# First slab of a fused two-layer block: sums of x taken pair by pair, casts and a quarter of the normalisation on Pool, the root written for VectorE first

## What was changed

Pool takes the bf16 casts of slabs 0 and 1 from VectorE. `stats(0)` runs pair by pair, the mean's two matmuls and then the mean square's two for each. For slab 0 ScalarE copies the mean to SBUF and squares the copy; Pool subtracts and multiplies the last two chunks (6 and 7), VectorE the other six. The root is written twice, to bank 5 for VectorE and then to SBUF for Pool. H's chunks are written and used in the order 0, 1, 2, 3, 6, 7, 4, 5, and VectorE's list for slab 0 is interleaved anew with the weight halves, in that same order. Some counts and banks follow.

```diff
+FIRST_CHUNKS = [0, 1, 2, 3, 6, 7, 4, 5]
 def half_bank(n):
-    return ([0, 1, 2, 3, 6, 7, 2, 3] + [6, 7, 4, 5] * 2 + [4, 5, 6, 7] * 4)[n]
+    return ([0, 1, 2, 3, 6, 7, 1, 2] + [6, 7, 4, 5] * 2 + [4, 5, 6, 7] * 4)[n]
...
 # pool_program
+    def cast_quarter(i, k):
+        e.wait_ge((c.sXQ if i else c.sXP)[k], 16)
+        e.tensor_copy(out=hs(c, i, 2 * k, 2), in_=xs(c, i, 2 * k, 2)).then_inc(c.sXK, 1)
+
+    for k in range(4):
+        cast_quarter(0, k)
+    part = three(c.TT[:, 3072:4096], 2)
+    e.wait_ge(c.sLM, 1)
+    e.tensor_tensor(out=part, in0=three(xs(c, 0, 6, 2), 2), in1=over(ln_small(c, 0, 1), 2), op=ALU.subtract
+                    ).then_inc(c.sPU, 1)
+    e.wait_ge(c.sLP, 1)
+    e.wait_ge(c.sPU, 1)
+    e.tensor_tensor(out=three(stage_d(c, 0, 6, 2), 2), in0=part, in1=over(ln_small(c, 0, 2), 2), op=ALU.mult
+                    ).then_inc(c.sPU, 1)
+    for k in range(4):
+        cast_quarter(1, k)
...
 # pe_program, stats
+        if i == 0:
+            for k in range(4):
+                e.wait_ge(c.sXK, k + 1)
+                for g in (2 * k, 2 * k + 1):
+                    mm = e.matmul(bank(c, bm), c.OM[:, :], hs(c, s, g, 1), start=(g == 0), stop=(g == NCH - 1))
+                if k == 3:
+                    mm.then_inc(c.sSTM, 1)
+                e.wait_ge(c.sSQ, k + 1)
+                for g in (2 * k, 2 * k + 1):
+                    mm = e.matmul(bank(c, b2), c.OM[:, :], ys(c, s, g, 1), start=(g == 0), stop=(g == NCH - 1))
+            mm.then_inc(c.sST, 1)
+            return
...
 # pe_program, first_half
-            for g in range(NCH):
+            for m, g in enumerate(FIRST_CHUNKS if i == 0 else range(NCH)):
                 if j == 0 and fo == 0:
-                    e.wait_ge(c.sHA, 8 * s + g + 1)
+                    e.wait_ge(c.sHA, 8 * s + m + 1)
                     if s == 0:
-                        e.wait_ge(c.sDH, g + 1)
+                        e.wait_ge(c.sDH, m + 1)
...
 # act_program, ln_a
-        e.activation(out=a, in_=bank(c, ln_banks(i)[0]), func=AF.Square).then_inc(c.sLA, 1)
+        mean = bank(c, ln_banks(i)[0])
+        if i == 0:
+            mean = ln_small(c, 0, 1)
+            e.copy(out=mean, in_=bank(c, 4)).then_inc(c.sLM, 1)
+            e.wait_ge(c.sLM, 1)
+        e.activation(out=a, in_=mean, func=AF.Square).then_inc(c.sLA, 1)
...
-        e.activation(out=rr, in_=rr, func=AF.Exp, scale=-0.5).then_inc(c.sLA, 1)
+        e.activation(out=rr, in_=ln, func=AF.Exp, scale=-0.5).then_inc(c.sLA, 1)
+        if i == 0:
+            e.wait_ge(c.sLA, la(i, 3))
+            e.activation(out=ln, in_=ln, func=AF.Exp, scale=-0.5).then_inc(c.sLP, 1)
...
 # dve_program
     split()
-    xb(0)
-    for n in range(5):
-        dh(n)
-    ln0_norm(0)
-    for n in range(5, 8):
-        dh(n)
-    xb(1)
-    for n in range(8, 16):
+    dh(0)
+    dh(1)
+    ln0_sub(0, 0)
+    d1(0)
+    ln0_sub(0, 1)
+    dh(2)
+    ln0_d(0, 0)
+    ln0_d(0, 1)
+    dh(3)
+    ln0_sub(0, 2)
+    ln0_d(0, 2)
+    for n in (6, 7, 4, 5, 8, 9, 10, 11, 12, 13, 14, 15):
         dh(n)
```

More of the change, by code:

```diff
@@ L30 @@
 SEMS = [
-    "sCON", "sME", "sCS", "sSS", "sSL", "sSX", "sDH",
+    "sCON", "sME", "sCS", "sSS", "sSL", "sSX", "sDH", "sXK", "sLM", "sLP", "sPU",
     "sXP0", "sXP1", "sXP2", "sXP3", "sXQ0", "sXQ1", "sXQ2", "sXQ3", "sX2", "sX3",
@@ L322, in ln_small, with ln_rr, sb, ud @@
     return c.LN[:, o:o + 512]
+def ln_rr(c, i):
+    return bank(c, 5) if i == 0 else ln_small(c, i, 2)
+FIRST_CHUNKS = [0, 1, 2, 3, 6, 7, 4, 5]
+def sb(i, k):
+    return 4 * i + k + (i == 0)
+def ud(i, k):
+    return 4 * i + k + (i == 0)
 def ln_banks(i):
@@ L404, in stage_d @@
 def stage_d(c, i, g, n=1):
-    o = 2048 * i + W * (g % 4)
+    o = 2048 * i + W * (g % 4) if i or g < 6 else 4096 + W * (g - 6)
     return c.YF[:, o:o + W * n]
@@ L606, in stats @@
         bm, b2 = ln_banks(i)
-        if 2 <= i < 4:
+        if i == 0:
[10 more added lines that the diff above has]
+            return
+        if i == 1:
+            e.wait_ge(c.sXK, 8)
+        elif i < 4:
             e.wait_ge(c.sXC, i - 1)
         else:
-            e.wait_ge(c.sXB, 4 * i + 4 if i < 2 else i + 5)
-        e.wait_ge(c.sSQ, 4 * i + 4 if i < 2 else i + 7)
+            e.wait_ge(c.sXB, i - 3)
+        e.wait_ge(c.sSQ, 8 if i == 1 else i + 7)
         if i >= 6:
@@ L614, in stats @@
         elif i >= 4:
-            e.wait_ge(c.sSB, 4 * (i - 1))
+            e.wait_ge(c.sSB, sb(i - 2, 3))
         elif i >= 1:
@@ L629, in scale @@
             e.wait_ge(c.sSL, 1)
-        before = {6: 3, 7: 4, 8: 5, 9: 6, 12: 9, 13: 10, 14: 11, 15: 12, 16: 15, 17: 16}
+        before = {6: 2, 7: 3, 8: 7, 9: 8, 12: 9, 13: 10, 14: 11, 15: 12, 16: 15, 17: 16}
         if n >= 20:
@@ L634, in scale @@
             e.wait_ge(c.sDH, before[n])
-        elif n in (10, 11, 18, 19):
-            e.wait_ge(c.sSB, 4 if n < 16 else 8)
+        elif n == 10:
+            e.wait_ge(c.sSB, sb(0, 2))
+        elif n == 11:
+            e.wait_ge(c.sUD, ud(0, 2))
+        elif n in (18, 19):
+            e.wait_ge(c.sSB, sb(1, 3))
         r, h = n % 8 + 8 * (n // 16), n // 8 % 2
@@ L668, in first_half @@
                 e.wait_ge(c.sDH, 16)
-            for g in range(NCH):
+            for m, g in enumerate(FIRST_CHUNKS if i == 0 else range(NCH)):
                 if j == 0 and fo == 0:
-                    e.wait_ge(c.sHA, 8 * s + g + 1)
+                    e.wait_ge(c.sHA, 8 * s + m + 1)
                     if s == 0:
-                        e.wait_ge(c.sDH, g + 1)
+                        e.wait_ge(c.sDH, m + 1)
                 mm = e.matmul(bank(c, i % 4), c.W1B[:, 1024 * g + 128 * fo:1024 * g + 128 * (fo + 1)],
-                              hs(c, s, g, 1), start=(g == 0), stop=(g == NCH - 1))
+                              hs(c, s, g, 1), start=(m == 0), stop=(m == NCH - 1))
             mm.then_inc(c.sMT, 1)
@@ L915, in ln_a @@
     def ln_a(i):
-        a, rr = ln_small(c, i, 0), ln_small(c, i, 2)
+        a, rr = ln_small(c, i, 0), ln_rr(c, i)
         e.wait_ge(c.sSTM, i + 1)
         if i >= 2:
-            e.wait_ge(c.sUD, 4 * (i - 1))
-        e.activation(out=a, in_=bank(c, ln_banks(i)[0]), func=AF.Square).then_inc(c.sLA, 1)
+            e.wait_ge(c.sUD, ud(i - 2, 3))
+        mean = bank(c, ln_banks(i)[0])
[4 more added lines that the diff above has]
+        e.activation(out=a, in_=mean, func=AF.Square).then_inc(c.sLA, 1)
         if i == 1:
@@ L925, in ln_a @@
         e.wait_ge(c.sD1, i + 1)
-        e.activation(out=rr, in_=a, func=AF.Ln, scale=1.0 + EPS, bias=con(c, c.KE2)).then_inc(c.sLA, 1)
+        ln = ln_small(c, i, 2)
+        e.activation(out=ln, in_=a, func=AF.Ln, scale=1.0 + EPS, bias=con(c, c.KE2)).then_inc(c.sLA, 1)
         e.wait_ge(c.sLA, la(i, 2))
-        e.activation(out=rr, in_=rr, func=AF.Exp, scale=-0.5).then_inc(c.sLA, 1)
+        e.activation(out=rr, in_=ln, func=AF.Exp, scale=-0.5).then_inc(c.sLA, 1)
+        if i == 0:
+            e.wait_ge(c.sLA, la(i, 3))
+            e.activation(out=ln, in_=ln, func=AF.Exp, scale=-0.5).then_inc(c.sLP, 1)
     def ln_rs(i):
@@ L955, in ln_h @@
     def ln_h(i, g):
-        e.wait_ge(c.sUD, 4 * i + g // 2 + 1)
+        if i == 0 and g >= 6:
+            e.wait_ge(c.sPU, 2)
+        else:
+            e.wait_ge(c.sUD, ud(i, g // 2))
         e.activation(out=hs(c, i, g, 1), in_=stage_d(c, i, g), func=AF.Identity,
@@ L970, in act_program @@
     ln_a(0)
-    for g in range(NCH):
+    for g in FIRST_CHUNKS:
         ln_h(0, g)
@@ L1099, in xb @@
         s = i % 4
[L1100 to L1104, removed]
         e.wait_ge(c.sED, 96 + 8 * (s + 1))
@@ L1149, in ln0_sub @@
         if k == 0:
-            e.wait_ge(c.sLA, la(i, 1))
+            if i == 0:
+                e.wait_ge(c.sLM, 1)
+            else:
+                e.wait_ge(c.sLA, la(i, 1))
             if i == 1:
@@ L1160, in ln0_d @@
         e.wait_ge(c.sLA, la(i, 3))
-        e.wait_ge(c.sSB, 4 * i + k + 1)
+        e.wait_ge(c.sSB, sb(i, k))
         if k >= 2:
@@ L1164, in ln0_d @@
         e.tensor_tensor(out=three(stage_d(c, i, 2 * k, 2), 2), in0=three(tt(c, i)[:, o:o + 1024], 2),
-                        in1=over(ln_small(c, i, 2), 2), op=ALU.mult).then_inc(c.sUD, 1)
+                        in1=over(ln_rr(c, i), 2), op=ALU.mult).then_inc(c.sUD, 1)
     def ln0_xn(i, g):
@@ L1169, in ln0_xn @@
         e.wait_ge(c.sLA, la(i, 5))
-        e.wait_ge(c.sSB, 4 * i + g // 2 + 1)
+        if i == 0 and g >= 6:
+            e.wait_ge(c.sPU, 1)
+        else:
+            e.wait_ge(c.sSB, sb(i, g // 2))
         e.scalar_tensor_tensor(out=t, in0=t, scalar=1.0, in1=ln_small(c, i, 1), op0=ALU.mult, op1=ALU.mult,
```

## The computation

```python
xn = _layernorm(x, axis=-1)
x = x + _L0_attn_ref(xn, ...) + _L0_ffn_ref(xn, ...)

def _L0_ffn_ref(x, ...):                     # x here is xn
    residual = x
    mu = jnp.mean(x, axis=-1, keepdims=True)
    var = jnp.mean(jnp.square(x - mu), axis=-1, keepdims=True)
    h = (x - mu) * jax.lax.rsqrt(var + EPS) * ln_gamma + ln_beta
    hf = h.reshape(-1, H)
    w1 = _dequant(fc1_q, fc1_scales, G)      # (q - 128) * scale
    y = hf @ w1 + fc1_bias
    y = jax.nn.silu(y)
    w2 = _dequant(fc2_q, fc2_scales, G)
    z = y @ w2 + fc2_bias
    return residual + 0.5 * z.reshape(residual.shape)
```

## The kernel as it stood

| | us |
|---|---|
| median of 3 runs | 1421.42 |
| lowest and highest | 1417.72, 1421.64 |
| the profiled execution's own time | 1421.33 |
| its span on the slowest core (core 5) | 1419.7 |
| spans of the eight cores | 1408.5 to 1419.7 |
| PE busy (share of the span) | 1372.9 (97%) |
| DVE busy | 651.5 (46%) |
| ACT busy | 600.7 (42%) |
| POOL busy | 146.0 (10%) |

### One profiled run, no edit

How to read it: one execution, slowest core, us unless ns; L and a number is a source line. 1 busy time by engine, 2 the same in 40 slices (tenths; PEclk the granted TensorE clock), 3 DMA queues, 4 the chain that set the end, 5 groups by cost and what they waited for, 6 DMA issues and landing times.

```text
span 1419.7 us, 22305 instructions; the slowest of 8 cores (1408.5 to 1419.7 us)
## 1 busy us (share of the span) xinstructions
PE 1372.9 (97%) x8096; PEld 565.5 (40%) x8096; DVE 651.5 (46%) x1009; ACT 600.7 (42%) x669; POOL 146.0 (10%) x240
## 2 busy tenths in 40 slices
PE   4998899999999999999999999999999999989999
PEld 1343344444444444444433333333333333323333
DVE  7888522531552696232667225542244411343214
ACT  5675032032023233333256555545555455444451
POOL 0000000000000003540122001220012200112000
PEclk8999999999999999999999999999999999999999
DMA  9413996674742537750577227972178721687412
GB/s 263 157 60 70 244 273 143 176 185 109 226 134 52 171 101 227 252 193 1 105 106 110 54 90 145 154 106 58 53 158 156 107 64 45 149 186 105 76 51 75
DMA packets 64490, 184.09 MB, mean 130 GB/s; under 512 B 7408, under 2 KB 7536, under 8 KB 60800
## 3 DMA queue, kind: packets, MB, share of 16 engines
q0 software_dynamic: 29792, 73.41, 29.6%
q1 hardware_dynamic: 34592, 109.24, 25.0%
HBM read 214.08 MB, written 20.97 MB: 166 GB/s over the span
## 4 chain that ended last, share of the span: by engine, by line
PE 88%; DMA 4%; DVE 3%; issue 2%; ACT 2%; SPq 0%; DVEq 0%; ACTq 0%; POOLq 0%
PE PS L817 18%; PE PS L802 16%; PE PS L674 14%; PE PS L702 13%; PE PS L772 8%; PE PS L853 5%; PE PS L834 5%; PE PS L766 4%; PE PS L862 2%; DMA XO<-x1sp 2%; PE PS L619 1%; DMA AR<-wvo 1%; DMA SC<-fc1s 1%; PE PS L622 1%; DMA X<-x 1%
## 5 line engine op out<-in xcount | busy, mean ns | idle before, releaser
L1079 ACT ACTIVATE PT<-PS,NBP 128x2048 bf16<-128x2048 f32 x96 | 188.8, 1967 | 190.4 <-PE PS L834 190.4
L674 PE MATMUL PS<-H,W1B 128*128 128x512 bf16 x1024 | 234.1, 385 | 18.3 <-ACT H L957 8.1
L802 PE MATMUL PS<-Y,BR 128*128 128x512 fp8e4 x1024 | 234.2, 380 | 0.0
L702 PE MATMUL PS<-Y,W2B 128*128 128x512 bf16 x1024 | 222.8, 379 | 0.7 <-DVE X L1237 0.7
L963 ACT ACTIVATE Y<-PS,CO 128x512 bf16<-128x512 f32 x128 | 87.0, 686 | 273.2 <-PE PS L674 273.2
L674 PEld LDWEIGHTS PS<-H,W1B 128*128 128x128 bf16 x1024 | 99.8, 99 | 144.8 <-issue 32.9
L702 PEld LDWEIGHTS PS<-Y,W2B 128*128 128x128 bf16 x1024 | 99.8, 98 | 121.5 <-issue 1.8
L802 PEld LDWEIGHTS PS<-Y,BR 128*128 128x128 fp8e4 x1024 | 94.2, 98 | 130.5 <-issue 26.9
L1403 DVE TENSOR_SCALAR Y<-PS,CO 128x512 fp8e4<-128x512 f32 x128 | 95.5, 749 | 106.9 <-PE PS L817 106.6
L1085 ACT ACTIVATE PT<-PS,NBP 128x1024 bf16<-128x1024 f32 (+3 forms) x128 | 94.5, 789 | 113.0 <-PE PS L834 112.9
L1237 DVE SCALAR_TENSOR_TENSOR X<-PS,X 128x512 f32<-128x512 f32 x128 | 87.9, 689 | 107.1 <-PE PS L702 107.1
(11 more groups left out here) (115 smaller groups left out, 1221.4 us busy)
## 6 DMA issues: line engine op xcount, KB each, us to landing
WR<-wa POOLq DMA_DIRECT2D x80, 256.0 KB, 4.8
WX<-wa POOLq DMA_DIRECT2D x80, 256.0 KB, 5.0
ZI<-w2l POOLq DMA_DIRECT2D x16, 1024.0 KB, 7.5
BR<-w SPq DMA_DIRECT2D x32, 512.0 KB, 3.4
x1sp<-X SPq DMA_DIRECT2D x4, 2048.0 KB, 6.5
XO<-x1sp SPq DMA_DIRECT2D x32, 256.0 KB, 6.3
out<-XO SPq DMA_DIRECT2D x32, 256.0 KB, 5.6
TI<-fc1q SPq DMA_DIRECT2D x12, 512.0 KB, 8.1
```

The costliest lines, as they stand in the source:

```text
L674: mm = e.matmul(bank(c, i % 4), c.W1B[:, 1024 * g + 128 * fo:1024 * g + 128 * (fo + 1)], hs(c, s, g, 1), start=(g == 0), stop=(g == NCH - 1))
L702: mm = e.matmul(bank(c, i % 4), c.W2B[:, 1024 * g + 128 * d:1024 * g + 128 * (d + 1)], ys(c, s, g, 1), start=(g == 0), stop=(g == NCH - 1))
L802: mm = e.matmul(pb, c.BR[:, 4096 * (b % 2) + 128 * g:4096 * (b % 2) + 128 * (g + 1)], c.Y1[:, W * g:W * (g + 1)], start=(g == 0), stop=(g ...
L1079: e.activation(out=c.PT[:, 2048 * (t % 2):2048 * (t % 2 + 1)], in_=c.PS[:, 0:2048], func=AF.Exp, scale=0.125, bias=c.NBP[:, p:p + 1]).then ...
```

## Measured

Run time stayed within half a per cent, down by 0.28%.

| | before | with the change |
|---|---|---|
| median of 7 runs, us | 1420.9 | 1418.51 |
| lowest, us | 1417.72 | 1415.95 |
| ratio, with its 95% interval | | 0.9972 [0.996, 0.9984] |
| the profiled execution's own time, us | 1421.33 | 1416.75 |
| span of its slowest core, us | 1419.7 (core 5) | 1415.2 (core 3) |

The ratio is worth 4.0 us of 1420.9; the ends of its interval are 2.3 and 5.7 us. Three of the changed kernel's seven runs had one die at a lower clock; the ratio leaves them out and the median does not, so the ratio is the measure.

A forecast was written before the change was run, and what follows sets the result against it. A serial chain feeding TensorE (x, sums, root, VectorE, ScalarE) was the bound: subtraction 2.3 us earlier, VectorE's list 0.5 us less, first tile left about 2.5 us earlier, gain kept to the end. Predicted 1418.9 us, range 1415.8 to 1421.8.

The forecast's parts named there:

- 2.5 us were forecast: At the first tile: TensorE leaves it about 2.5 us earlier, and that gain, 0.18% of the span, should last.
- Sums under the landing of x: First slab: twelve of sixteen sum matmuls run while x lands; VectorE's subtraction starts near 17.0 us, 2.3 us earlier.
- VectorE's list is 0.5 us shorter and ends near 28.2: VectorE, first slab: a subtraction and product (about 1.2 us each) go to Pool, three weight halves (0.63 each) come in.
- Pool looks cheap enough: Pool's casts take about 0.95 us a pair, barely longer than VectorE; its two f32 operations have about 4 us slack each.
- The gain survives to the end: After the first tile, counts and not the clock release work, even the 158 us transfer, so the gain should last.
- a cost of ScalarE's: First slab: ScalarE pays a copy and a second root, yet its eight pieces of 0.73 us also end near 28.
- the way to a slower kernel: Pool's f32 operations run slow and slow VectorE; H's chunks 6, 7 some 5 us late, 1424 us; slower by over 0.3%: 0.06.

## Review

### Why the prediction was right, and the step that it did not see

The kernel became faster by a ratio of 0.9972 [0.996, 0.9984], about 4.0 us; 2.5 us were forecast, which lies inside the interval (2.3 to 5.7). The main cause is that VectorE, whose list for the first slab sets the end of the first tile, gets the sums earlier and has a quarter of the normalisation less to do. Its first subtraction moved from 19.03 to 16.62 us (means over the eight cores of one execution), and the first tile's end, seen in the scale matmuls behind it, from 31.79 to 28.52, which is 3.27 us. Added to the kernel before one after the other, the early sums brought that end to 30.35; the new list, the casts on Pool and the root in a bank, still without Pool's quarter (the last two of the eight chunks), left it at 30.82; Pool's quarter brought it to 28.52.

- "Sums under the landing of x": right. It was forecast that VectorE would start near 17.0 us; it was 16.90 on the core profiled. With the sums put back behind the landing alone, the tile's end went to 31.48 us and the ratio was 1.0022 [0.9991, 1.0054].
- "VectorE's list is 0.5 us shorter and ends near 28.2": right, it ended at 28.27. It has no slack: with Pool's quarter given back to VectorE alone, the tile's end moved by 2.30 us, the length of two operations. The early sums alone, put into the kernel before, gave only 1.44 us of the 3.27; the rest needs Pool's quarter.
- "Pool looks cheap enough": the casts were sized rightly (forecast 0.95 us a pair, measured 1.04), though half as long again as VectorE's 0.69 and not "barely longer". They carry nothing of the gain: with the casts of both slabs back on VectorE the tile's end was 28.48 us and the ratio 0.9967 [0.9955, 0.9978]; VectorE waits in those places anyhow. About 4 us of slack were forecast for each of Pool's two f32 operations. They took 2.35 us each, and what was left was 1.9 us between the subtraction and the product, and about 1.1 between the product's end (23.52) and ScalarE's turn to it (24.6, four pieces after 21.72).
- "The gain survives to the end": right. It was 3.27 us at the first tile, 3.60 behind the long transfer at 158 us and 3.63 at the last matmul. That these agree so closely is in part luck, since in the other runs the last matmul of one execution departed by up to 1.5 us from what the first tile said.

The size was low by 0.8 us at the first tile, for two reasons. The forecast's own terms, 2.3 for the earlier start and 0.5 for the shorter list, make 2.8, and it said 2.5. And the terms were taken from one core: in the kernel before, that core did not wait for the mean square, and four of the eight did, for 0.40 to 1.10 us, 0.44 on the mean of all eight. Over the eight cores the start came 2.41 us earlier and the way from it to the tile's end fell from 12.76 to 11.90 us; without that wait 0.42 of this is left, close to the 0.5. Timeline of the kernel before, core 3, TensorE and VectorE:

```profile
18.86 3.15 PE L622 MATMUL PS<-Y,OM 128*128 128x512 bf16 x8
```

```profile
22.18 0.69 DVE L1121 TENSOR_TENSOR LN<-PS,LN 128x512 f32<-128x512 f32 x1 [1.10 <-PE PS L622]
```

The eight matmuls took 3.15 us here and 1.89 on the core that the sum was taken from. With the change VectorE waits for the mean square on none of the eight cores.

The step that was missing is the price of VectorE and Pool reading SBUF at the same time, which the second root avoids. The prediction booked that root as a cost of ScalarE's and named, as the way to a slower kernel, that Pool's product might slow VectorE beside it. That way was real, and the root in bank 5 of PSUM, where the matmuls write, is what closes it; the change had it built in, so on this point the forecast was right without seeing why. With VectorE's root in SBUF, once for both engines or in a buffer of its own, its two products took 4.51 us instead of 2.35, the tile's end went to 31.19 and 31.20 us, and the ratios were 0.9971 [0.9933, 1.001] and 1.0 [0.9976, 1.0024]: the times alone would not have shown it, since both intervals overlap that of the change; the trace does. Of the 2.68 us at the tile, 0.23 are a later first subtraction. From the first subtraction to the tile's end it is 11.90 us with the change, 14.34 and 14.35 with VectorE's root in SBUF, and 14.35 where VectorE does all eight chunks: with the root in SBUF, giving a quarter to Pool is worth nothing.

The Trainium skill has this rule in "SBUF — State Buffer", section "Who interferes with whom": a VectorE instruction with two SBUF inputs contends with a Pool instruction that reads SBUF, the contention is an exclusive lock, and issue order decides who blocks; with at most one SBUF input, outside the modes that use both ports, it does not contend. The runs agree: one product, Pool's, and the other product in turn would be 1.13 + 2.35 + 1.13 = 4.61 us, and 4.51 was measured; with one operand in PSUM two products took 2.35 beside Pool's.

The three parts that matter (early sums 2.96 us, Pool's quarter 2.30, the root in the bank 2.68, each by undoing it alone) add up to more than the 3.27 they bring together. The root in the bank and Pool's quarter are one gain counted twice: with the root in SBUF the quarter brings nothing, and two products that read it there took 2.35 us as long as Pool did not work. The early sums cost more to undo (2.96) than they bring alone (1.44), since the new list has only two weight halves ahead of the first subtraction and VectorE stands idle (3.58 us on one core) when the mean is late. Whether the new order of the list is needed at all is open: no run has the early sums and Pool's quarter with the old order. With the change VectorE still waits for the mean on seven of the eight cores, for 0.5 to 1.5 us, and a weight half takes 0.63.

### What to carry to other kernels

When work is moved to Pool, look at which operands VectorE reads at the same time: a product with one operand in PSUM ran beside Pool's at full speed (2.35 us for two); with both in SBUF the two engines took turns (4.51 us) and moving the work was worth nothing. Before work is taken off an engine, look at whether it waits there: the casts filled idle time and were free where they were. Take a sum from all cores where their waits differ, since the core read here hid a wait of 0.4 to 1.1 us that four others had. And judge a part of a change with the other parts in place: Pool's quarter brought 2.30 us with VectorE's root in PSUM and nothing with it in SBUF.

### What the hardware showed that was not expected

- VectorE's f32 product with two SBUF operands and Pool's exclude each other in time, whether the two read the same root or separate ones: 4.51 us for two of VectorE's (2.35 undisturbed), 2.68 to 3.40 for Pool's (2.35).
- Pool's f32 subtraction and product of 128x1024 took 2.35 us where VectorE took 1.22 as a single row and about 1.13 back to back; its cast took 1.04 where VectorE's took 0.69.
- In the kernel before, the eight mean-square matmuls took 1.89 us on one core and 3.15 on another, with the granted clock at 1.00 in the records of both stretches. Why is not shown.
